# Carrying attention's first two steps and part of the last combination beside the expert blocks

**Trace summary.** One profiled execution on the slowest core, in us unless ns is written; L12 is line 12 of the kernel. 1 busy time (PEld: TensorE's weight loads), 2 busy tenths in 40 slices (PEclk: granted clock), 3 DMA queues, 4 the chain that ended last, 5 costly groups with the idle time before them and its releaser, 6 DMA issues.

```text
span 2971.5 us, 74414 instructions
## 1 busy us (share of the span) xinstructions
PE 2356.3 (79%) x24646; PEld 1531.0 (52%) x24646; DVE 2184.9 (74%) x6265; ACT 1633.5 (55%) x3370; POOL 1528.2 (51%) x1644
## 2 busy tenths in 40 slices
PE   2278849999999588337897599999999999959990
PEld 1267737777777477226786133333333333328880
DVE  3677757788776566768876588888888888836775
ACT  1246625555555466125575277666666767637770
POOL 4762054666644577673301745656665552146871
PEclk9999969999999799558899699999999999979995
DMA  8144322323321343333322211111111111012336
GB/s 174 43 112 118 91 79 75 83 78 82 83 69 44 99 121 106 94 90 96 99 82 64 62 34 48 47 40 40 47 53 40 38 44 43 14 35 79 85 86 180
DMA packets 250055, 222.86 MB, mean 75 GB/s; under 512 B 67078, under 2 KB 230668, under 8 KB 249164
## 3 DMA queue, kind: packets, MB, share of 16 engines
q1 hardware_dynamic: 216028, 148.82, 18.5%
q0 software_dynamic: 33664, 69.27, 7.8%
HBM read 114.00 MB, written 107.53 MB: 75 GB/s over the span
## 4 chain that ended last, share of the span: by engine, by line
PE 51%; DVE 16%; POOL 11%; issue 9%; DMA 5%; ACT 5%; SPq 2%; DVEq 0%; POOLq 0%; ACTq 0%
PE PS L567 9%; POOL choice_outputs L1183 8%; PE PS L764 8%; PE PS L571 6%; PE PS L733 5%; PE PS L712 5%; PE PS L660 4%; DVE xr L1346 3%; DVE mxs L1654 3%; ACT arena L913 2%; PE PS L782 2%; PE PS L716 2%; PE PS L720 2%; POOL slot_inputs L1174 2%; PE PS L741 1%
## 5 line engine op out<-in xcount | busy, mean ns | idle before, releaser
L1031 ACT ACTIVATE arena<-PS 128x512 f32<-128x512 f32 (+1 forms) x1344 | 700.7, 586 | 298.7 <-PE PS L733 177.2
L1174 POOL DMA_INDIRECT slot_inputs<-xs,slots x512 | 511.3, 999 | 444.1 <-PE PS L733 223.6
L1654 DVE TENSOR_REDUCE mxs<-PS 128x1 f16<-128x512 f32 x1024 | 651.3, 686 | 119.3 <-PE PS L712 109.4
L1248 POOL DMA_INDIRECT G<-block_outputs,places x256 | 253.0, 988 | 525.0 <-DMA block_outputs<-arena 288.0
L712 PE MATMUL PS<-w,q 96*128 96x512 f16 x1024 | 400.7, 392 | 38.9 <-DVE mxs L1654 37.4
L733 PE MATMUL PS<-q,w 100*128 100x512 f16 x1024 | 393.7, 387 | 18.4 <-ACT arena L1031 18.3
L913 ACT ACTIVATE arena<-PS 128x256 f16<-128x256 f32 (+2 forms) x586 | 257.3, 440 | 253.8 <-PE PS L571 190.7
L1183 POOL DMA_INDIRECT choice_outputs<-arena x284 | 322.0, 1134 | 134.6 <-issue 82.4
L1658 DVE TENSOR_REDUCE mxs<-PS 128x2 f16<-128x320 f32 x512 | 243.3, 493 | 117.4 <-PE PS L720 112.3
L571 PE MATMUL PS<-ident,arena 128*128 128x128 f32 x1084 | 205.0, 291 | 138.0 <-DMA arena<-slot_inputs 81.0
L970 ACT ACTIVATE arena<-PS,b1c 128x256 f32<-128x256 f32 x568 | 223.0, 475 | 97.0 <-PE PS L567 65.6
(11 more groups left out here) (216 smaller groups left out, 4308.1 us busy)
## 6 DMA issues: line engine op xcount, KB each, us to landing
arena<-slot_inputs SPq DMA_DIRECT2D x284, 129.0 KB
block_outputs<-arena SPq DMA_DIRECT2D x142, 128.0 KB, 1.7
qk_parts<-qk SPq DMA_DIRECT2D x64, 256.0 KB
G<-choice_outputs SPq DMA_DIRECT2D x64, 256.0 KB
q<-qk_parts SPq DMA_DIRECT2D x128, 96.0 KB
slot_inputs<-xs,slots POOLq DMA_INDIRECT x512
qk_parts<-qk SPq DMA_DIRECT2D x64, 128.0 KB
W<-qk_parts SPq DMA_DIRECT2D x128, 48.0 KB
```

The source lines that it names most:

```text
L1031: activate(pT[:, u % PTR, 0:n], PS[:, SC0 + u % NSC[a], 0:n], ACT.Exp, scale=SCALE).then_inc(s_pe, 1)
L1174: g.indirect_dma_start(Xs, bass.IndirectOffsetOnAxis(ap=slots[:, s, c, k:k + 1], axis=0), xs[:, n % XSR, c if f % 2 else 0, k], None).then ...
L1248: g.indirect_dma_start(G[:, s % 2, k, c], None, Ys, bass.IndirectOffsetOnAxis(ap=places[:, s, c, k:k + 1], axis=0))\
L1654: vec.tensor_reduce(mxs[:, m % 2, p % NT, QROWS + col:QROWS + col + 1], PS[:, MX0 + u % NMX], AX, ALU.max)\
```

**Starting point.**

| | before |
|---|---|
| time, median of 3 runs | 2966.67 us (2966.05 to 2967.77) |
| the profiled execution's own time, and its span | 2973.21 us, 2971.5 us |
| granted TensorE clock, mean | 0.917 |
| busy: TensorE, VectorE, ScalarE, GpSimd | 79%, 74%, 55%, 51% |
| share of the chain of waits: TensorE, VectorE, GpSimd, issue | 51%, 16%, 11%, 9% |
| GpSimd's row scatters of the odd expert stages (L1183) on that chain | 8% |
| the router's ones-products (L601) | 640 of 167 ns each |
| mean busy share of the 16 DMA engines by fortieths, last four | 0.1, 0.2, 0.3, 0.6 |

**Task.**

```python
x = x + 0.5 * moe0(layernorm(x))          # top 2 of 8 experts, hidden 256, silu(x w1) * (x w3) then w2
x = x + attention0(layernorm(x))          # 16 heads of 8, causal window of 32
x = x + 0.5 * moe0(layernorm(x))
x = x + 0.5 * moe1(layernorm(x))          # top 2 of 8 experts, hidden 512, gelu(x W1 + b1) W2 + b2
zn = layernorm(x) * ln_w + ln_b
x = x + zn + attention1(zn)               # 16 heads of 8, all 512 keys
x = x + 0.5 * moe1(layernorm(x))

# router: logits -> two largest experts of each token -> weights of the two
# expert output of a token = sum over its two experts of weight * ffn_e(token)
```

**Change tried.** The two first attention steps `t = -3` and `t = -2` leave the attention's loop and are issued, three positions to a block, beside blocks 60 to 70 of `ffn(0)` and `ffn(2)`. The rows of the first four sequences must then be done early. So the blocks are no longer sorted by expert over all 16 sequences, but in segments that end at the sequences of `CUTS`, with the experts in turn in each segment. In `ffn(3)` segments end at sequences 8 and 12, and the combination, its fetch and the store of the output of sequences 0 to 11 are put beside blocks 49 to 71, one in every second block. The router's steps beside the blocks are spread over nine blocks instead of seven, and the positions take 5 products of 40 to 8 columns instead of 14 of 8 columns. The listing of the blocks works on up to 24 pairs of segment and expert instead of 8 experts. The count of blocks stays 71.

```diff
+CUTS = [[4], [], [4], [8, 12]]
+PARTS = 3
+RAMP = 60
+RSTEP = 3
...
+        def ramp_steps(f, b):
+            n = RSTEP * (b - RAMP)
+            return [(i // POS - 3, i % POS) for i in range(n, n + RSTEP) if 0 <= i < 2 * POS] if f % 2 == 0 else []
+
+        EARLY_SEQS = CUTS[0][0]
+        EARLY_BLOCKS = FULL + 4 * EARLY_SEQS + E - 1
...
+        def whole(s):
+            return NBLK if s >= CUTS[3][-1] else 4 * min(c for c in CUTS[3] if c > s) + E - 1
+
+        BEHIND = CUTS[3][-1]
+
+        def summed(b):
+            s = (b - whole(0) - XRING - 2) // 2
+            return s if 0 <= s < BEHIND and (b - whole(0)) % 2 == 0 else None
...
# SyncE, ffn
+                    if f == 3 and b < NBLK and summed(b + 1) is not None:
+                        out_and_fetch(summed(b + 1))
...
+                    if f % 2 == 0 and b == NBLK + STLAG - 2:
+                        first_parts()
...
+            def out_and_fetch(s):
+                if s >= 2:
+                    sp.wait_ge(s_cmb, nth(3, s - 2))
+                    sp.dma_start(ov[s - 2], xr[:, s - 2]).then_inc(s_out, 16)
+                if valid(s):
+                    fetch(3, s)
...
# SyncE, attention
+                def both_parts(n):
+                    parts(n, 0, s_ql, s_qw, [s_q3])
+                    parts(n, 1, s_kl, s_kw, s_k3)
+
+                def main():
+                    for k in range(YRING):
+                        sp.wait_ge(s_yst[k], block_stored(2 * a, last_in(k, YRING)))
+                    for t in range(-1, SEQS):
...
+                return lambda: both_parts(0), main
...
-            ffn(3)
-            fetch(3, 0)
-            fetch(3, 1)
-            for s in range(SEQS):
-                sp.wait_ge(s_cmb, nth(3, s))
-                sp.dma_start(ov[s], xr[:, s]).then_inc(s_out, 16)
-                if valid(s + 2):
-                    fetch(3, s + 2)
+            ffn(3)
+            for s in range(BEHIND, SEQS + 2):
+                out_and_fetch(s)
...
# TensorE, router_positions
-                for k in range(NT + 1):
-                    o = PS[:, b, k * E:(k + 1) * E]
-                    for i in range(k):
-                        ins = mm(o, ones16[:], oh16[:, i], start=i == 0, stop=i == NT - 1 or (k == NT and i == NT - 1))
-                    if k < NT:
-                        ins = mm(o, below[:], oh16[:, k], start=k == 0, stop=True)
+                mm(PS[:, b, 0:(NT + 1) * E], below[:], flat(oh16[:]), start=True, stop=False)
+                for d in range(1, NT + 1):
+                    ins = mm(PS[:, b, d * E:(NT + 1) * E], ones16[:], flat(oh16[:, 0:NT + 1 - d]), start=False, stop=d == NT)
...
# TensorE, ffn
                     beside_block(b)
+                    for t, p in ramp_steps(f, b):
+                        ramp(t, p)
...
# VectorE, ffn
+                    if 1 <= b <= NBLK:
+                        parted(b - 1)
                     beside_block(b)
+                    for t, p in ramp_steps(f, b - 1):
+                        ramp(t, p)
...
+                    if f == 3 and summed(b) is not None:
+                        combine(3, summed(b))
...
-            for s in range(SEQS):
+            for s in range(BEHIND, SEQS):
                 combine(3, s)
...
# VectorE, listing of the blocks
+            def list_blocks(f, first, n, m):
+                chunk = 1024 // m
+                for at in range(0, n, chunk):
+                    c = slice(at, min(n, at + chunk))
+                    w = c.stop - c.start
+                    ge, tg = tge(0, w, m), tge(1, w, m)
+                    link(vec.tensor_tensor(ge, bcast(bidx[:, c], m), bcast(tend[0:1, 0:m], w, 1), ALU.is_ge))
+                    link(vec.tensor_tensor(tg, ge, bcast(tdel[0:1, 0:m], w, 1), ALU.mult))
+                    link(vec.tensor_reduce(toff[:, c], tg, AX, ALU.add))
+                    steps = estep[:].rearrange("p j e -> p (j e)")[:, 0:m - 1]
+                    link(vec.tensor_tensor(ge[:, :, 0:m - 1], ge[:, :, 0:m - 1], bcast(steps, w, 1), ALU.mult))
+                    link(vec.tensor_reduce(teid[:, c], ge[:, :, 0:m - 1], AX, ALU.add))
...
# GpSimd, attention
                 def rows_in(s, i):
                     c, k = i // NT, i % NT
+                    if i == 0 and s in (0, EARLY_SEQS):
+                        for n in range(YRING):
+                            pool.wait_ge(s_yst[n], block_stored(fc, last_in(n, YRING, NBLK if s else EARLY_BLOCKS)))
```

More of the change, by code:

```diff
@@ L348, in beside, with last_in @@
                 return []
-            return [(s, b - 1 - APART * (s - JOIN)) for s in range(JOIN, SEQS) if 0 <= b - 1 - APART * (s - JOIN) <= 6]
-        def last_in(k, ring):
-            return (NBLK - 1 - k) // ring * ring + k
+            return [(s, b - 1 - APART * (s - JOIN)) for s in range(JOIN, SEQS) if 0 <= b - 1 - APART * (s - JOIN) <= 8]
+        def last_in(k, ring, most=NBLK):
+            return (most - 1 - k) // ring * ring + k
+        def whole(s):
[4 more added lines that the diff above has]
+            return s if 0 <= s < BEHIND and (b - whole(0)) % 2 == 0 else None
         def rows_here(f, s):
@@ L436, in rest_listed, with ffn @@
                 sp.wait_ge(s_pad, (1 + (f + 1) * E) * 16)
-            def ffn(f):
+            def ffn(f, first_parts=None):
                 if f % 2 == 0:
@@ L474, in fetch @@
             def fetch(f, s):
-                if s == 0:
+                if s == 0 or (f == 3 and whole(s) > whole(s - 1)):
                     for k in range(XRING):
-                        sp.wait_ge(s_ysc[k], block_done(f, last_in(k, XRING)))
+                        sp.wait_ge(s_ysc[k], block_done(f, last_in(k, XRING, whole(s) if f == 3 else NBLK)))
                 if s >= 2:
@@ L526, in window_values @@
                           .then_inc(s_vw[n % 2], 16)
[L528 to L537, removed]
+                def both_parts(n):
[5 more added lines that the diff above has]
+                    for t in range(-1, SEQS):
+                        if not a and valid(t + 1):
+                            window_values(t + 1)
+                        if valid(t + 1):
+                            q_strips(t + 1)
+                            k_strips(t + 1, 0)
+                            k_strips(t + 1, 1)
+                        if valid(t + 2):
+                            both_parts(t + 2)
+                return lambda: both_parts(0), main
             def between(f):
@@ L620, in routers, with ffn @@
                         setup()
-            def ffn(f):
+            def ffn(f, ramp=None):
                 C, F = HID[f], HID[f] * P
@@ L688, in ffn @@
                         pe.wait_ge(s_rpr, nth(f, JOIN - 1))
+                    for s, k in beside(f, b):
+                        if k == 7:
+                            pe.wait_ge(s_rpr, nth(f, s))
                     if b >= LAG:
@@ L875, in hook, with ramp @@
                         router_logits(fr, t - 1, tb(a, p))
[L877 to L896, removed]
+                def ramp(t, p):
+                    if not full and (t, p) == (-3, 0):
+                        pe.wait_ge(s_aw, 1)
+                        pe.wait_ge(s_br, 16)
+                    hook(t, p)
@@ new lines, in main @@
+                def main():
+                    pe.wait_ge(s_yev, blk(2 * a, NBLK - 1))
+                    for t in range(-1, SEQS + 2):
+                        for p in range(POS):
+                            for part in range(HG if full else 2):
+                                if valid(ahead(t, p)[0]):
+                                    maxima(*ahead(t, p), part)
+                                if valid(t) and (full or part == 0 or p % HG == HG - 1):
+                                    scores(t, p, part)
+                                if part == (1 if full else 0):
+                                    middle(t, p)
+                            if p == 0 and full and valid(t - 1):
+                                values(t - 1, POS - 1)
+                            if p < 2 and not full and valid(t - 1):
+                                values(t - 1, POS - HG + p)
+                            if p >= (1 if full else HG) and valid(t):
+                                values(t, p - (1 if full else HG))
+                            hook(t, p)
@@ L898, in _ @@
+                return ramp, main
             routers(0)
-            ffn(0)
-            attention(0)
+            ramp, local_attention = attention(0)
+            ffn(0, ramp)
+            local_attention()
             ffn(1)
             routers(2)
-            ffn(2)
-            attention(1)
+            ramp, full_attention = attention(1)
+            ffn(2, ramp)
+            full_attention()
             ffn(3)
@@ L1083, in hook, with ramp, main @@
                         out(t, p // HG - 1)
[L1085 to L1094, removed]
+                def ramp(t, p):
+                    hook(t if p else t - 1, (p - 1) % POS)
+                def main():
```

(93 more changed lines are left out.)

198 lines of the change are left out of this document (78 added, 120 removed).

**Outcome.** The edit hardly moved the run time (+0.33%).

The changed kernel takes 2979.05 us, median of 12 runs (2971.48 to 2984.38), against 2969.03 us for the kernel before in the same comparison: a ratio of 1.0033, interval 1.0024 to 1.0043. It is a little slower, where 87 us less were forecast.

What follows compares the result with a forecast made beforehand. The prediction held that no engine is full where the change acts, so waits bound it. Pauses 50, end of ffn(3) 25, position products and router 15, less listing 3, gave 87 us off: 2880 us, range 2845 to 2915.

Steps and rivals of the forecast that it cites:

- The two large gains: Shorter TensorE pauses before both attentions, net 50 us, and twelve fewer combinations after ffn(3), 40 us before their cost beside blocks.
- the router's part: Router steps spread beside blocks of ffn(0) and ffn(2) shorten the first blocks a little; 15 us together with cheaper position products.
- The pauses before the attentions: After ffn(0) and ffn(2): TensorE's 48 us pauses fall to 15, last eleven blocks lengthen about 8 us; net 50 in all.
- The combinations left at the end: After ffn(3): four combinations stay instead of sixteen, at 3.3 us each; twelve fewer remove 40 us.
- The blocks beside which the combinations stand: Last 23 blocks of ffn(3): VectorE rises to 3.5 us a block; with waits between engines they cost 15 us.
- The position products: In the two attentions: five products instead of fourteen spare TensorE about half a microsecond a sequence, at most 16 us.
- The listing: Before ffn(3): longer listing costs VectorE some 8 us, mostly hidden behind the last scatters; 3 us counted as loss.
- The way to the other side: VectorE's in-order waits for gathers and fetches stall some 45 blocks by 3 us or more, about 3015 us; slower: chance 0.04.

**Why the prediction was wrong.**

The forecast was 2880 us, 87 us less; measured were 2979 us. The two large gains came as forecast; the cost in ffn(3) was put at 15 us and was 50.9, and the router's part, forecast as a small gain, was a loss. **The main cause of the outcome is that work put beside blocks put new waits into queues that work in order: about 44 us in ffn(3) by the place of a fetch ahead of the block loads in SyncE's order, and about 34 us in ffn(0) and ffn(2) by the router's new schedule.** With the fetch alone moved three blocks later the kernel took 2934.4 us, with the router's schedule alone put back 2940.3 us, with both 2898.3 us, against 2966.6 us before. Even so it stays 18 us above the forecast: with both, ffn(0) and ffn(2) are still 12.0 and 18.6 us longer than in the kernel before, where 8 us each were forecast.

- **The pauses before the attentions.** Forecast: 48 us of TensorE's standstill each, cut to 15 us, and 8 us more on the blocks beside which the steps stand; net 50 us. Measured: standstills of 19.2 and 11.6 us. From the last block of the expert stage to the first block of the next one the changed kernel is 26.4 and 47.2 us shorter, and blocks 60 to 70 are 9.1 us longer in ffn(0) and 12.7 us in ffn(2). Net 51.8 us. The 47.2 us also hold 7.6 us by which the second attention's probabilities run faster (936.7 to 929.0 us from first to last) and 3.8 us lost to the longer listing of the blocks; without both the net is 48.0 us. This step was right in its sum, but not pause by pause: the first is worth 17.3 us, the second 30.7. The 14 us between projections and scores on which the estimate of 15 rested hold for the first attention only; in the second they were 7.9 us.
- **The combinations left at the end.** Forecast 40 us less; measured 76.1 to 37.2 us, 38.9 less. Right.
- **The blocks beside which the combinations stand.** This is the first step that failed: "2.3 us more in every second block bring VectorE to 3.5 us a block, and with the waits between engines I put 15 us on the last 23 blocks." Measured: 50.9 us on ffn(3). The 3.5 us themselves were right: with the fetch moved, blocks 50 to 70 take 3.5 us each and the stage is 7.3 us longer than before. What the sum left out is that SyncE both fetches for the combinations and loads the blocks. Its fetch waits for the combination two sequences back, which VectorE does three blocks before the block of the fetch, and the loads stand behind it. That closes a loop: a load, its landing, the turn on TensorE, VectorE's eviction and the combination behind it, the store and the fetch on SyncE, and then the load of the block two further on. Two blocks pass in each round, and a round takes 11.3 us. The loads do not run less far ahead than before: in both kernels a load is issued one or two blocks before its block is turned (in blocks 44 to 70, 2.4 to 4.3 us ahead in the kernel before, where it waits for the scatter of the block eight back). What changed is that they come two by two every 11.3 us instead of one every 3.1 us. With the fetch three blocks later the same loop lets five blocks through, by the program's order; if a round still took 11.3 us, that would be 2.3 us a block (an estimate), less than the 3.5 us that VectorE needs. SyncE's wait for the combinations fell from 65.9 us in 105 to 0.3 us in 40, and TensorE's wait for the blocks' loads from 19.4 us in 50 to 2.0 us in 40.
- **The router's part.** This is the second step that failed: "spread router steps shorten the first blocks a little: 15 us together" with the shorter position products. Measured over blocks 0 to 60: 8.7 us longer in ffn(0), 34.7 us in ffn(2). With the old schedule back, ffn(0) was 5.3 us and ffn(2) 28.4 us shorter. With three sequences under way at once the new schedule puts the position products into the down product's banks instead of the router's own; TensorE now waits for VectorE's eviction of the block three back before them, and for VectorE's reading before the next down product. Added alone to the old schedule, this cost 12.0 us in blocks 5 to 20 of ffn(2) and 0.5 us in ffn(0). VectorE's new order, activations before router steps, cost 7.2 us in those blocks of ffn(2) and 5.4 us in ffn(0), which is all that the schedule cost there. A further 9.5 us of ffn(2) lie in blocks 20 to 30; the order is 3.2 us of them and the bank 1.9, the rest was not isolated.
- **The position products**, which count the tokens sent to each expert, were sized too high as well: half a microsecond a sequence, at most 16 us. From the first start to the last end, fourteen took 0.50 us and five take 0.28, so 7 us over the 32 sequences of the two attentions (an estimate). The attentions' probabilities run 1.9 and 7.6 us faster from first to last; that this comes from the position products was not isolated.
- **The listing**, VectorE's table of the rows and the expert of each block. Forecast: 8 us longer before ffn(3), 3 us of them not hidden. It grew by 11.1 us, from 5.6 to 16.7 us, and 3.8 us show: from the last probabilities of the attention to the first block it is 44.2 us before and 47.9 after. The net was right. VectorE's listing ended 7.7 us before the first load then, and 0.8 us before it now. Not counted were the longer listings inside ffn(0) and ffn(2): with the router's schedule put back, blocks 20 to 30 still take 2.5 and 2.0 us more than before. The choice of places for the gathers, in 24 instead of 16 pieces, may be in the 2.0 and 5.4 us that blocks 30 to 60 are longer; that part was not isolated.
- **The way to the other side** was named as "in-order waits of VectorE for gathers and fetches" with 3015 us. In-order waits did undo the gain, at 2.5 us a block in blocks 50 to 70 of ffn(3), but it was SyncE that waited, for VectorE; the waits of 2830 to 2935 us hold none of VectorE for a fetch.

The reading that misled was to price each piece by the busy time it adds to the fullest engine. SyncE's busy time says nothing of its waits: in the kernel before it already waited 31.4 of 50 us for the scatters, without harm, since one load went out every 3.1 us and TensorE did not wait for them. It became the limit by the new wait, for work that itself depends on the loads that SyncE issued just before.

**What to carry to other kernels.**

Work placed beside a running loop costs what it adds to the fullest engine only if no queue that feeds the loop waits inside it; go through each queue's order, the DMA issuing one first, and ask of each new wait whether what it waits for depends on transfers that the same queue issued just before. If so, follow the loop once around, and divide its time by the iterations that it lets through: here 11.3 us by two, against 3.1 us a block. Putting the fetch behind three more loads was worth 44 us. Before a step is moved to a bank that another engine empties late, look at what that engine does between; sharing it can cost more than the overlap gives.

**What the runs showed of the hardware.**

Small products follow each other far faster than their own duration. TensorE's timeline of the kernel before, four of the rows of one sequence's positions, and of the changed kernel, all of them:

```profile
700.49 0.18 PE L603 MATMUL PS<-oh,below 128*128 128x8 f16 x1
700.53 0.17 PE L601 MATMUL PS<-oh,ones 128*128 128x8 f16 x1
700.55 0.17 PE L603 MATMUL PS<-oh,below 128*128 128x8 f16 x1
...
700.75 0.24 PE L601 MATMUL PS<-oh,ones 128*128 128x8 f16 x4
```

```profile
725.14 0.19 PE L644 MATMUL PS<-oh,below 128*128 128x40 f16 x1
725.18 0.24 PE L646 MATMUL PS<-oh,ones 128*128 128x32 f16 x4
```

One product of 8 columns takes 167 ns, but the starts are 20 to 40 ns apart, 25 ns on the mean over the fourteen (0.33 us from the first start to the last). The Trainium skill says so too (TensorE: Matmul & The Clock Gate, section "Wait — 56ns, not 53.3ns?"): start to start never drops below about 25 ns however few the columns. The rows agree, within the 10 ns in which they are told.

Starving TensorE costs a second time. In the starved stretch of ffn(3) its mean granted clock is 0.79, a mixture of the two levels of 1.2 and 2.4 GHz. Between 2877 and 2891 us it changes from one to the other (after the window and its length come the busy times of TensorE, weight loads, VectorE, ScalarE and GpSimd, then the granted clock, the DMA share and GB/s):

```profile
2877.30:2884.00 6.70, 4.38 (x27) 3.58 (x28) 3.21 (x8) 1.90 (x5) 1.53 (x2) 0.50 0.18 58
2884.10:2890.80 6.70, 3.60 (x51) 3.28 (x48) 3.64 (x9) 2.93 (x8) 2.32 (x3) 1.00 0.60 165
```

TensorE had stood idle for 4.92 us until 2879.61, and the lower level began in that pause, at 2877.2. The 24 down products at 2882.66, which lie across the change, took 2.17 us; the 24 at 2886.20, at the full clock, took 1.50 us. With the fetch moved the clock is 1.00 from 2845 to 2885 us, and the same products take 1.50 us there too. How much of a round the lower clock costs was not isolated. The Trainium skill (same page, section "What's actually happening") describes a clock that is halved while TensorE idles and released by activity; the granted clock of 0.50 and 1.00 in these rows agrees.
